# Layer-norm statistics from H by mean-and-variance instructions, and row maxima spread with a one-column stationary operand

## The chip, the cores and the metric

The kernel runs on one core of a Trainium2 chip. The metric is the device time of one execution in microseconds (us); the median of three runs is given. A core has five engines with instruction streams of their own that meet at semaphores: PE (TensorE, with its weight loads shown as PEld), DVE (VectorE), ACT (ScalarE), POOL (GpSimd) and SP (SyncE, which issues the DMAs here).

## The reference, cut to what matters

32 sequences of 512 tokens, 64 features each, go through an embedding and four residual layers. Each layer takes the layer norm of the residual stream `h`:

```python
def _layernorm(x, axis=-1, eps=1e-05):
    m = jnp.mean(x, axis=axis, keepdims=True)
    v = jnp.var(x, axis=axis, keepdims=True)
    return (x - m) / jnp.sqrt(v + eps)
...
h = tok(x)                                   # token embedding + position embedding
h = h + attention0(_layernorm(h))            # softmax(q k^T / 8) x
h = h + routed_ffn(_layernorm(h))            # Wi, two expert layers with relu, Wo
h = h + attention1(_layernorm(h))            # with v and Wo
h = h + mixture_ffn(_layernorm(h))           # gate, top 2 of 8, gelu, down
```

## The kernel before, in words

The residual stream stays in SBUF as `H` [128 partitions, 32 sequences, NT = 4 tiles, 64 features]. One pass over the 32 sequences is made per layer, one sequence per step. The order of each engine's instructions is written out by hand: every engine has its own loop over the sequences (`sweep`, two steps per turn of the hardware loop; `sweep4`, four), with the first and last steps unrolled, and semaphores hold the engines together. Layers overlap at their seams: near the end of a layer the norms of the next one's first sequences are made.

The layer norm of a sequence is split. In the kernel before, DVE sums each row (`norm_sum`, L636); POOL turns the sums into negative means (`norm_centre`, L344) and adds these to `H`, giving `XC` (L350); DVE squares `XC` (L640), sums the squares (L642) and makes variance plus epsilon (L644, all in `norm_squares`); POOL raises this to -0.5 (`norm_scale`, L356), scales `XC` to `XN` (L363) and to `XS`, rounded for the fast matmul (L368), and writes the rounding rest (L371). PE then turns `XS` (`turn`, L960) and ACT copies the result to `X2` (L449). `XC`, `XS` and the statistics have two buffers, `XN` four. POOL's loop makes the centre of sequence i+4 and then the scale of i+3. On DVE the sum runs one sequence ahead of the squares (`sum_on` i+5, `squares_on` i+4).

Attention, one step: PE spreads the row maxima of sequence i over a row of PSUM (`spread_max`, L1026: four matmuls, each with a column of `nmax` broadcast to 128x128 as the stationary operand and an identity `IR` of 128 columns as the moving one), projects i+1 (L1002, L1003), turns i+2 (L960), makes scores (L1038, L1039), scores of i+1 for the maxima (L1013) and the products with the values (L1047). ACT reads row 0 of the spread alone (L492), copies the projection (`QH`, L477) and takes exponentials (L499). DVE makes the low part of the projection (`Q2`, L726), the first two maxima of i+1 (L732), finishes i-1 (L739, L741, and the add into `H`, L743), then the last two maxima, then squares and sum of the next norms.

Routed layer, one step: PE turns i+2 (L960), enters i+1 (L1108, L1109), leaves i-2 (`leave0`, L1133), turns i-3 back (L992) and makes the eight routed products (L1124). DVE adds i-3 back (L794), takes a sum, applies layer 1 of i-1 (`layer1`, L786), takes the squares and adds the experts' weights (L772).

Mixture, one step: PE's products (L1195, L1196, L1215) fill the step, with the gate's scores (L1172) and the turn of the masks (`turn_masks`, L1179); DVE sorts and chooses the gates (L825 to L851, with MAX8 in L833) and adds back (L794). A sum stands inside `gate_choose`, the squares after the add.

At the start, DVE makes one-hot rows (L629) for the embedding, and `first_norms` stands between them from the 24th on; PE multiplies these with the tables (L928, L930) and ACT copies them into `H` (L412).

Of the kernel before, what the change touches and what calls it, by code (L numbers as in the profile page):

```python
# [26 lines left out]
P = 128  # L27
# [13 lines left out]
CONSTS = 8  # L41
# [31 lines left out]
class NormSignals:  # L73


    def __init__(self, sem, tag):
        self.xh_done = sem(f"{tag}_xh_done")
        self.sqsum_ready = sem(f"{tag}_sqsum_ready")
        self.sum_ready = sem(f"{tag}_sum_ready")
        self.xc_ready = sem(f"{tag}_xc_ready")  # L80
        self.sq_ready = sem(f"{tag}_sq_ready")
# [94 lines left out]
def tower_kernel(nc, tokens, route, pack, experts, out):  # L176
# [3 lines left out]
    with ExitStack() as ctx:  # L180
# [32 lines left out]
        ninv = sb("ninv", [P, NT])  # L213
# [16 lines left out]
        stat = sb("stat", [P, 2, 4, NT])  # L230
        var = sb("var", [P, NT])
        XC = sb("XC", [P, 2, NT, D])
        SQ = sb("SQ", [P, NT, D])
# [46 lines left out]
        mean_done, sigma_done, xn_done = sem("mean_done"), sem("sigma_done"), sem("xn_done")  # L280
# [46 lines left out]
        def _(pool):  # L327
# [3 lines left out]
            pl.memset(ninv[:, :], -1.0 / D).then_inc(consts_set, 1)  # L331
# [9 lines left out]
            def norm_centre(s, before, phase, i, par):  # L341

                pool.wait_ge(s.sum_ready, i + 1)
                pl.tensor_tensor(stat[:, par, 1, :], stat[:, par, 0, :], ninv[:, :], ALU.mult).then_inc(mean_done, 1)  # L344
                pool.wait_ge(mean_done, phase * NSEQ + i + 1)
                if not known(i) or i >= 2:
                    pool.wait_ge(s.var_ready, i - 1)
                elif before is not None:
                    pool.wait_ge(before.var_ready, NSEQ - 1 + i)
                pl.tensor_tensor(XC[:, par, :, :], hb(i), over(stat[:, par, 1, :], D), ALU.add)\  # L350
                    .then_inc(s.xc_ready, 1)

            def norm_scale(s, before, phase, i, par, lane):

                pool.wait_ge(s.var_ready, i + 1)
                pl.tensor_tensor(stat[:, par, 3, :], stat[:, par, 2, :], half[:, :], ALU.pow).then_inc(sigma_done, 1)  # L356
                pool.wait_ge(sigma_done, phase * NSEQ + i + 1)
                if (s is a0 or s is a1) and (not known(i) or i >= 4):
# [3 lines left out]
                scale = over(stat[:, par, 3, :], D - 1)  # L362
                pl.tensor_tensor(XN[:, lane, :, 1:D], XC[:, par, :, 1:D], scale, ALU.mult).then_inc(xn_done, 1)  # L363
# [4 lines left out]
                pl.tensor_tensor(XS[:, par, :, 1:D], XC[:, par, :, 1:D], scale, ALU.mult).then_inc(s.xh_done, 1)  # L368
# [5 lines left out]
            def centre_on(s, before, after, phase, i, par):  # L374

                if has(i):
                    norm_centre(s, before, phase, i, par)
                elif after is not None:
                    norm_centre(after, s, phase + 1, i - NSEQ, par)

            def scale_on(s, before, after, phase, i, par, lane):
                if has(i):
                    norm_scale(s, before, phase, i, par, lane)
                elif after is not None:
                    norm_scale(after, s, phase + 1, i - NSEQ, par, lane)

            def norms(s, before, after, phase):
                def body(i, par, lane):
                    centre_on(s, before, after, phase, i + 4, par)
                    scale_on(s, before, after, phase, i + 3, 1 - par, (lane + 3) % 4)  # L390
# [4 lines left out]
            norm_centre(a0, None, 0, 0, 0)  # L395
            for i in range(3):
                norm_centre(a0, None, 0, i + 1, 1 - i % 2)
                norm_scale(a0, None, 0, i, i % 2, i)
# [168 lines left out]
        def _(dve):  # L567
# [140 lines left out]
            def sum_on(s, after, i, par):  # L708

                if has(i):  # L710
                    norm_sum(s, i, par)
                elif after is not None:
                    dve.wait_ge(s.h_done, i - NSEQ + 1)
                    norm_sum(after, i - NSEQ, par)
# [632 lines left out]
```

## Time and profile before

| | us |
|---|---|
| median of three runs | 981.36 |
| lowest and highest | 980.45, 982.9 |
| the profiled execution | 982.62 |
| its span in the profile | 980.8 |

The profile page gives each engine's busy time of the span: PE 917.0 us (93%), DVE 639.7 (65%), ACT 549.0 (56%), POOL 485.0 (49%). These are averages over stages that have different limits, so the rows below are taken stage by stage. In a timeline each line gives start and duration in us, engine, line of the kernel, operation, what it writes and reads, and in square brackets how long the engine had been idle before it and what ended that. A line with xN merges N instructions, and its duration is that of them all. Matmuls are pipelined, so the distance from one start to the next says more than a duration.

### The profile page before, as it was taken

The page shows a single profiled execution, that of the slowest core. Times are in us where ns is not written, and L with a number is a line of the kernel's source. Part 1 is how long each engine was busy: PE and PEld are TensorE (multiplying, and loading weights), DVE is VectorE, ACT ScalarE, POOL GpSimd, SP SyncE. Part 2 cuts the span into 40 slices and gives each one's busy share as a digit, 9 for nine tenths or more (in the row PEclk, how much of TensorE's full clock was granted, in tenths as well). Part 3 has the DMA queues.
Part 4 walks back from the last instruction along what each step waited for, and adds up shares of the span by engine and source line. Part 5 has one row for each costly group of instructions (what it writes and reads, how often), then busy time and mean ns, then how long its engine had stood idle before and what let it go on. Part 6 is the DMA issues. An engine that isn't in the chain of part 4 may idle for free.

```text
span 980.8 us, 20932 instructions
## 1 busy us (share of the span) xinstructions
PE 917.0 (93%) x6198; PEld 647.7 (66%) x6198; DVE 639.7 (65%) x1842; ACT 549.0 (56%) x1067; POOL 485.0 (49%) x780
## 2 busy tenths in 40 slices
PE   4879999999998888888999999998999999999998
PEld 3657676767665555555666676766777777777775
DVE  5766877777777888886777878785434444344331
ACT  2325565665655555554656565655566566655664
POOL 0064455554558888992545454545443434434310
PEclk9979999999999999999999999999999999999999
DMA  4000000000001222210000000000000000000000
GB/s 98 2 2 1 2 0 0 0 0 0 1 2 46 64 54 60 58 44 1 1 1 0 0 0 0 1 1 2 12 17 11 16 16 11 16 11 16 17 12 22
DMA packets 18991, 15.10 MB, mean 15 GB/s; under 512 B 5762, under 2 KB 18946, under 8 KB 18946
## 3 DMA queue, kind: packets, MB, share of 16 engines
q1 hardware_dynamic: 18946, 14.52, 5.4%
q8 instruction: 26, 0.43, 0.2%
q14 instruction: 19, 0.16, 0.0%
HBM read 10.32 MB, written 4.19 MB: 15 GB/s over the span
## 4 chain that ended last, share of the span: by engine, by line
PE 69%; POOL 12%; DVE 10%; issue 7%; DMA 1%; POOLq 0%; ACT 0%; DVEq 0%; SPq 0%
PE bank L1215 12%; PE bank L1047 9%; PE bank L1195 7%; PE bank L1196 6%; PE bank L1013 5%; PE bank L960 5%; DVE nmax L732 4%; POOL stat L356 4%; PE bank L1038 4%; PE bank L1039 4%; PE bank L1026 3%; PE bank L985 2%; POOL XN L363 2%; POOL XS L368 2%; POOL XS L371 2%
## 5 line engine op out<-in xcount | busy, mean ns | idle before, releaser
L732 DVE TENSOR_REDUCE nmax<-bank 128x1 fp32r<-128x512 f32 x256 | 170.2, 686 | 47.5 <-PE bank L1013 47.2
L344 POOL TENSOR_TENSOR stat<-stat,ninv 128x4 f32<-128x4 f32 x128 | 30.5, 238 | 309.9 <-DVE stat L636 309.9
L356 POOL TENSOR_TENSOR stat<-stat,half 128x4 f32<-128x4 f32 x128 | 134.2, 1048 | 97.0 <-DVE stat L644 94.4
L499 ACT ACTIVATE PT<-bank 128x512 f32<-128x512 f32 x256 | 146.0, 596 | 60.7 <-PE bank L1039 55.5
L548 ACT ACTIVATE PT<-bank 128x512 f32<-128x512 f32 x256 | 132.5, 604 | 12.4 <-PE bank L1196 12.2
L1047 PE MATMUL bank<-PT,XN 128*64 128x256 f32 x1024 | 124.6, 385 | 0.0
L1215 PE MATMUL bank<-PT,W 128*64 128x256 f32 x1024 | 124.4, 385 | 0.0
L471 ACT ACTIVATE OT<-bank 128x256 f32<-128x256 f32 x96 | 36.8, 384 | 156.1 <-PE bank L1047 104.8
L449 ACT ACTIVATE X<-bank 128x512 fp32r<-128x512 f32 x128 | 76.2, 595 | 73.2 <-PE bank L960 73.2
L1013 PE MATMUL bank<-X,QH 128*128 128x512 f32 x256 | 108.3, 425 | 8.1 <-DVE nmax L732 1.4
L1038 PE MATMUL bank<-QH,X 128*128 128x512 f32 x256 | 112.8, 441 | 0.4 <-ACT Q L492 0.4
L1195 PE MATMUL bank<-X,WH 128*128 128x512 f32 x256 | 108.6, 424 | 0.8 <-ACT K L539 0.8
L1196 PE MATMUL bank<-K,WL 80*128 80x512 f32 x256 | 102.9, 402 | 0.0
L371 POOL TENSOR_TENSOR XS<-XN,XS 128x252 fp32r<-128x252 f32 x128 | 93.7, 732 | 18.3
L960 PE MATMUL bank<-W,XS 128*128 128x128 f32 x512 | 81.5, 282 | 22.4 <-POOL XS L371 22.4
L1039 PE MATMUL bank<-Q,X 128*128 128x512 f32 x256 | 101.1, 395 | 0.0
L1047 PEld LDWEIGHTS bank<-PT,XN 128*64 128x64 f32 x1024 | 67.8, 136 | 43.3 <-ACT PT L499 15.5
L960 PEld LDWEIGHTS bank<-W,XS 128*128 128x128 f32 x512 | 59.8, 142 | 55.3 <-POOL XS L371 24.1
L1215 PEld LDWEIGHTS bank<-PT,W 128*64 128x64 f32 x1024 | 68.1, 136 | 34.0 <-issue 5.0
L350 POOL TENSOR_TENSOR XC<-H,stat 128x256 f32<-128x256 f32 x128 | 79.0, 617 | 20.0 <-POOL stat L344 16.3
L363 POOL TENSOR_TENSOR XN<-XC,stat 128x252 f32<-128x252 f32 x128 | 77.6, 607 | 10.8 <-POOL stat L356 1.6
L794 DVE TENSOR_TENSOR H<-H,bank 128x256 f32 (+1 forms) x64 | 27.0, 421 | 84.6 <-PE bank L992 84.5
(138 smaller groups left out, 1646.6 us busy)
## 6 DMA issues: line engine op xcount, KB each, us to landing
WR<-experts SPq DMA_DIRECT2D x64, 129.0 KB, 2.0
out<-H SPq DMA_DIRECT2D x32, 128.0 KB, 1.7
W<-pack SPq DMA_DIRECT2D x5, 252.5 KB, 4.0
W<-pack SPq DMA_DIRECT2D x1, 251.5 KB, 4.7
W<-pack SPq DMA_DIRECT2D x1, 243.0 KB, 5.7
tk<-tokens SPq DMA_DIRECT2D x1, 64.0 KB, 4.5
route_sb<-route SPq DMA_DIRECT2D x1, 0.2 KB
```

Source lines behind the costliest of these rows:

```text
L356: pl.tensor_tensor(stat[:, par, 3, :], stat[:, par, 2, :], half[:, :], ALU.pow).then_inc(sigma_done, 1)
L499: sc_.activation(PT[:, par, kt, :], bank[4 + kt % 2][:, :], ACT.Exp, scale=SCALE).then_inc(s.e_ready, 1)
L548: sc_.activation(G[:, e, :], bank[UP[e % 4]][:, :], ACT.Gelu).then_inc(f1.gelu_ready, 1)
L732: v.tensor_reduce(nmax[:, par, t:t + 1], bank[2 + t % 2][:, :], axis=AX, op=ALU.max, negate=True).then_inc(s.max_ready, 1)
L960: last = nc.tensor.transpose(bank[0][:, t * P:(t + 1) * P], f32(XS[:, par, t, :]), w("ident"))
L1013: mm(bank[2 + t % 2][:, :], QH[:, par, t * P:(t + 1) * P], X2[:, par, :], start=True, stop=True).then_inc(s.s_ps, 1)
L1038: mm(o, X2[:, par, cols], QH[:, par, :], start=True, stop=False)
L1039: mm(o, X2[:, par, cols], Q2[:, par, :], start=False, stop=True).then_inc(s.st_ps, 1)
L1047: last = mm(bank[6][h * D:(h + 1) * D, 0:HALF], XN[:, lane, kt, :], PT[:, par, kt, h * HALF:(h + 1) * HALF], start=(kt == 0), stop=(kt == ...
L1195: mm(o, WH[:, a:a + HID], X2[:, par, :], start=True, stop=False)
L1196: mm(o, WL[0:D + 2 * NEXP1, a:a + HID], K2[0:D + 2 * NEXP1, par, :], start=False, stop=True)\
L1215: last = mm(bank[5 + par][h * D:(h + 1) * D, 0:HALF], w2[:, e, :], G[:, e, h * HALF:(h + 1) * HALF], start=False, stop=(e == NEXP1 - 1))
```

## The change

Mean and variance are taken by DVE straight from `H`: four `bn_stats` (one per tile of 64 features, six values each) and four `bn_aggr` that make mean and variance of these, then epsilon (set by a memset) is added. `moments` and `moments_end` stand together, one sequence nearer than the sum was, and without a wait for POOL's `XC` of the same sequence; a wait for the `XC` of two sequences earlier takes its place. POOL's mean product goes; its norm is one block per sequence (power, subtraction, two scalings, rest), and `XC` has one buffer. In the attention the statistics still stand behind the maxima; in the routed layer all of them stand ahead of `layer1`; in the mixture the four `bn_stats` stand where the sum stood, and the end after the add. `spread_max` loads one column of `nmax` and writes one row of PSUM.

```diff
-            pl.memset(ninv[:, :], -1.0 / D).then_inc(consts_set, 1)
...
-            def norm_centre(s, before, phase, i, par):
-
-                pool.wait_ge(s.sum_ready, i + 1)
-                pl.tensor_tensor(stat[:, par, 1, :], stat[:, par, 0, :], ninv[:, :], ALU.mult).then_inc(mean_done, 1)
-                pool.wait_ge(mean_done, phase * NSEQ + i + 1)
...
-                pl.tensor_tensor(XC[:, par, :, :], hb(i), over(stat[:, par, 1, :], D), ALU.add)\
-                    .then_inc(s.xc_ready, 1)
-
-            def norm_scale(s, before, phase, i, par, lane):
+            def norm(s, before, phase, i, par, lane):
 
                 pool.wait_ge(s.var_ready, i + 1)
-                pl.tensor_tensor(stat[:, par, 3, :], stat[:, par, 2, :], half[:, :], ALU.pow).then_inc(sigma_done, 1)
+                pl.tensor_tensor(rstd[:, :], VE[:, par, :], half[:, :], ALU.pow).then_inc(sigma_done, 1)
+                pl.tensor_tensor(XC[:, :, 1:D], H[:, bass.ds(i, 1), :, 1:D].rearrange("p a t d -> p (a t) d"),
+                                 over(MV[:, par, :, 0], D - 1), ALU.subtract).then_inc(s.xc_ready, 1)
                 pool.wait_ge(sigma_done, phase * NSEQ + i + 1)
+                pool.wait_ge(s.xc_ready, i + 1)
...
             def norms(s, before, after, phase):
                 def body(i, par, lane):
-                    centre_on(s, before, after, phase, i + 4, par)
-                    scale_on(s, before, after, phase, i + 3, 1 - par, (lane + 3) % 4)
+                    norm_on(s, before, after, phase, i + 3, 1 - par, (lane + 3) % 4)
...
-            def norm_sum(s, i, par):
-                v.tensor_reduce(stat[:, par, 0, :], hb(i), axis=AX, op=ALU.add).then_inc(s.sum_ready, 1)
-
-            def norm_squares(s, i, par):
-                dve.wait_ge(s.xc_ready, i + 1)
-                v.tensor_tensor(SQ[:, :, :], XC[:, par, :, :], XC[:, par, :, :], ALU.mult).then_inc(s.sq_ready, 1)
-                dve.wait_ge(s.sq_ready, i + 1)
-                v.tensor_reduce(var[:, :], SQ[:, :, :], axis=AX, op=ALU.add).then_inc(s.sqsum_ready, 1)
-                dve.wait_ge(s.sqsum_ready, i + 1)
-                v.tensor_scalar(stat[:, par, 2, :], var[:, :], 1.0 / D, EPS, ALU.mult, ALU.add)\
-                    .then_inc(s.var_ready, 1)
+            def moments(s, i, par):
+
+                for t in range(NT):
+                    ins = v.bn_stats(ST[:, par, t, :], H[:, bass.ds(i, 1), t, :].rearrange("p a d -> p (a d)"))
+                ins.then_inc(s.stats_ready, 1)
+
+            def moments_end(s, before, i, par):
+                dve.wait_ge(s.stats_ready, i + 1)
+                if not known(i) or i >= 2:
+                    dve.wait_ge(s.xc_ready, i - 1)
+                elif before is not None:
+                    dve.wait_ge(before.xc_ready, NSEQ - 1 + i)
+                v.memset(VE[:, par, :], EPS)
+                for t in range(NT):
+                    ins = v.bn_aggr(MV[:, par, t, :], ST[:, par, t, :])
+                ins.then_inc(s.pair_ready, 1)
+                dve.wait_ge(s.pair_ready, i + 1)
+                v.tensor_tensor(VE[:, par, :], VE[:, par, :], MV[:, par, :, 1], ALU.add).then_inc(s.var_ready, 1)
 
             def first_norms(s, i):
 
-                par = i % 2
                 dve.wait_ge(h0_ready, i + 1)
-                norm_sum(s, i, par)
-                if i >= 1:
-                    norm_squares(s, i - 1, 1 - par)
-                if i == 3:
-                    norm_sum(s, 4, 0)
-                    norm_squares(s, 3, 1)
+                moments(s, i, i % 2)
+                moments_end(s, None, i, i % 2)
...
-                    squares_on(s, after, i + 4, par)
-                    sum_on(s, after, i + 5, 1 - par)
+                    moments_on(s, after, i + 4, par)
+                    moments_end_on(s, before, after, i + 4, par)
...
-                sum_on(f0, a1, i + 5, 1 - par)
+                moments_on(f0, a1, i + 4, par)
+                moments_end_on(f0, a0, a1, i + 4, par)
                 if not known(i) or i >= 1:
                     layer1(i - 1, 1 - par)
-                squares_on(f0, a1, i + 4, par)
...
-                    gate_choose(i + 1, lambda: sum_on(f1, None, i + 5, 1 - par))
+                    gate_choose(i + 1, lambda: moments_on(f1, None, i + 4, par))
                     gate_masks(i + 1)
                 if not known(i) or i >= 1:
                     add_back(f1, i - 1)
-                squares_on(f1, None, i + 4, par)
+                moments_end_on(f1, a1, None, i + 4, par)
...
-                        last = mm(bank[7][:, t * P:(t + 1) * P], nmax[:, par, t:t + 1].to_broadcast([P, P]),
+                        last = mm(bank[7][0:1, t * P:(t + 1) * P], nmax[:, par, t:t + 1],
                                   IR[:, :], start=True, stop=True)
```

## Rows read from the trace of the kernel before

**Rows 1.** Busy time by stage (PE, PEld, DVE, ACT, POOL; then granted clock, DMA).

```profile
65.20:298.50 233.30, 227.96 (x1351) 160.28 (x1348) 176.78 (x383) 138.15 (x259) 118.96 (x195) 0.98 0.00 1
298.50:445.00 146.50, 122.55 (x645) 80.91 (x645) 121.88 (x289) 76.53 (x160) 130.83 (x197) 1.00 0.21 54
...
675.00:980.80 305.80, 300.72 (x2040) 217.08 (x2040) 119.10 (x684) 180.68 (x351) 106.61 (x171) 0.99 0.04 14
```

**Rows 2.** Timeline of POOL in the routed layer, one norm.

```profile
341.95 0.38 POOL L344 TENSOR_TENSOR stat<-stat,ninv 128x4 f32<-128x4 f32 x1
342.51 0.61 POOL L350 TENSOR_TENSOR XC<-H,stat 128x256 f32<-128x256 f32 x1 [0.18 <-POOL stat L344]
343.23 1.12 POOL L356 TENSOR_TENSOR stat<-stat,half 128x4 f32<-128x4 f32 x1
...
346.42 0.38 POOL L344 TENSOR_TENSOR stat<-stat,ninv 128x4 f32<-128x4 f32 x1
```

**Rows 3.** Timeline of PE in the routed layer, the turns of two steps.

```profile
342.05 0.66 PE L960 MATMUL bank<-W,XS 128*128 128x128 f32 x4 [0.49 <-POOL XS L371]
...
346.52 0.66 PE L960 MATMUL bank<-W,XS 128*128 128x128 f32 x4 [0.67 <-POOL XS L371]
```

**Rows 4.** Timeline of DVE in the routed layer, same step.

```profile
344.29 0.42 DVE L794 TENSOR_TENSOR H<-H,bank 128x256 f32 x1 [0.47 <-PE bank L992]
...
345.82 0.92 DVE L640 TENSOR_TENSOR SQ<-XC 128x256 f32<-128x256 f32 x1
```

**Rows 5.** Timeline of DVE in the first attention, one step.

```profile
178.88 0.42 DVE L640 TENSOR_TENSOR SQ<-XC 128x256 f32<-128x256 f32 x1
...
180.87 0.69 DVE L726 TENSOR_TENSOR Q<-bank,QH 128x512 fp32r<-128x512 f32 x1 [0.54 <-ACT QH L477]
...
184.38 0.43 DVE L743 TENSOR_TENSOR H<-H,ON 128x256 f32 x1
```

**Rows 6.** Timeline of PE in the first attention, same step.

```profile
179.03 0.66 PE L1026 MATMUL bank<-IR,nmax 128*128 128x128 f32 x4
179.52 0.44 PE L1002 MATMUL bank<-X,AH 128*128 128x512 f32 x1
179.81 0.40 PE L1003 MATMUL bank<-X,AL 128*128 128x512 f32 x1
180.04 0.60 PE L960 MATMUL bank<-W,XS 128*128 128x128 f32 x4
```

**Rows 7.** Timeline at the end of the embedding, DVE and PE.

```profile
62.17 0.42 DVE L640 TENSOR_TENSOR SQ<-XC 128x256 f32<-128x256 f32 x1 [1.40 <-POOL XC L350]
...
63.98 0.34 PE L928 MATMUL bank<-T,OH 128*128 128x64 bf16 x3 [4.04 <-DVE OH L629]
```

**Rows 8.** Busy time and granted clock in slices of 2 us, first and last of six.

```profile
64.00:66.00 2.00, 2.00 (x26) 1.90 (x27) 0.00 (x0) 0.38 (x1) 1.78 (x4) 0.50 0.00 0
...
74.00:76.00 2.00, 2.00 (x6) 1.53 (x5) 0.33 (x2) 1.03 (x2) 0.00 (x0) 0.50 0.00 0
```

**Rows 9.** Timeline of DVE in the mixture, the gate's MAX8.

```profile
746.18 0.36 DVE L833 MAX8 top<-g 128x8 f32<-128x8 f32 x4
```

**Rows 10.** Groups of instructions (busy us, mean ns; idle before): loads and reduce.

```profile
L1047 PEld LDWEIGHTS bank<-PT,XN 128*64 128x64 f32 x1024 | 67.8, 136 | 43.3 <-ACT PT L499 15.5
...
L642 DVE TENSOR_REDUCE var<-SQ 128x4 f32<-128x256 f32 x128 | 53.8, 420 | 4.4
...
L1026 PEld LDWEIGHTS bank<-IR,nmax 128*128 128x128 f32 x256 | 33.9, 191 | 28.5 <-DVE nmax L732 23.0 <-issue 5.4
```

**Rows 11.** Timeline of POOL in the first attention.

```profile
183.78 0.73 POOL L371 TENSOR_TENSOR XS<-XN,XS 128x252 fp32r<-128x252 f32 x1
```

**Rows 12.** Timeline of PE in the mixture, the gate's scores.

```profile
744.82 0.51 PE L1172 MATMUL bank<-GHL,X 128*128 128x16 f32 x4
745.26 1.08 PE L1215 MATMUL bank<-PT,W 128*64 128x256 f32 x8
```

**Rows 13.** Waits (waiting engine and line, releaser: us in total, times, longest).

```profile
PE bank L1179 <- DVE MK L851: 1.2, 2, 0.6
```

More of the change, by code:

```diff
@@ L40 @@
 CENTRE, LOWER, FUSE, FUSED, NORM = 8, 15, 17, 20, 24
-CONSTS = 8
+CONSTS = 7
 HIGHS, LOWS = 5, 6
@@ L77, in __init__ @@
         self.xh_done = sem(f"{tag}_xh_done")
-        self.sqsum_ready = sem(f"{tag}_sqsum_ready")
-        self.sum_ready = sem(f"{tag}_sum_ready")
+        self.stats_ready = sem(f"{tag}_stats_ready")
+        self.pair_ready = sem(f"{tag}_pair_ready")
         self.xc_ready = sem(f"{tag}_xc_ready")
-        self.sq_ready = sem(f"{tag}_sq_ready")
         self.var_ready = sem(f"{tag}_var_ready")
@@ L212, in tower_kernel @@
         half = sb("half", [P, NT])
-        ninv = sb("ninv", [P, NT])
+        rstd = sb("rstd", [P, NT])
         route_sb = sb("route_sb", [1, NSEQ * NG], I32)
@@ L228, in tower_kernel @@
         OP = sb("OP", [P, 2, SEQ], BF16)
[L230 to L233, printed above, removed]
+        ST = sb("ST", [P, 2, NT, 6])
+        VE = sb("VE", [P, 2, NT])
+        MV = sb("MV", [P, 2, NT, 2])
+        XC = sb("XC", [P, NT, D])
         XN = sb("XN", [P, 4, NT, D])
@@ L279, in tower_kernel @@
         dve_chain, gate_chain = sem("dve_chain"), sem("gate_chain")
-        mean_done, sigma_done, xn_done = sem("mean_done"), sem("sigma_done"), sem("xn_done")
+        sigma_done, xn_done = sem("sigma_done"), sem("xn_done")
         consts_set, ids_ready, pos_ready, parts_ready, prod_ready, fused_ready, prod_read = (
@@ L361, in norm_scale @@
                     pool.wait_ge(before.o_ps, NSEQ - 3 + i)
-                scale = over(stat[:, par, 3, :], D - 1)
-                pl.tensor_tensor(XN[:, lane, :, 1:D], XC[:, par, :, 1:D], scale, ALU.mult).then_inc(xn_done, 1)
+                scale = over(rstd[:, :], D - 1)
+                pl.tensor_tensor(XN[:, lane, :, 1:D], XC[:, :, 1:D], scale, ALU.mult).then_inc(xn_done, 1)
                 if not known(i) or i >= 2:
@@ L367, in norm_scale @@
                     pool.wait_ge(before.xt_ready, NSEQ - 1 + i)
-                pl.tensor_tensor(XS[:, par, :, 1:D], XC[:, par, :, 1:D], scale, ALU.mult).then_inc(s.xh_done, 1)
+                pl.tensor_tensor(XS[:, par, :, 1:D], XC[:, :, 1:D], scale, ALU.mult).then_inc(s.xh_done, 1)
                 pool.wait_ge(xn_done, phase * NSEQ + i + 1)
@@ L372, in norm_scale, with norm_on @@
                                  ALU.subtract).then_inc(s.xs_ready, 1)
-            def centre_on(s, before, after, phase, i, par):
+            def norm_on(s, before, after, phase, i, par, lane):
                 if has(i):
-                    norm_centre(s, before, phase, i, par)
+                    norm(s, before, phase, i, par, lane)
                 elif after is not None:
[L379 to L385, printed above, removed]
+                    norm(after, s, phase + 1, i - NSEQ, par, lane)
             def norms(s, before, after, phase):
                 def body(i, par, lane):
-                    centre_on(s, before, after, phase, i + 4, par)
-                    scale_on(s, before, after, phase, i + 3, 1 - par, (lane + 3) % 4)
+                    norm_on(s, before, after, phase, i + 3, 1 - par, (lane + 3) % 4)
                 sweep4(pool, body)
-            norm_centre(a0, None, 0, 0, 0)
             for i in range(3):
-                norm_centre(a0, None, 0, i + 1, 1 - i % 2)
-                norm_scale(a0, None, 0, i, i % 2, i)
+                norm(a0, None, 0, i, i % 2, i)
             norms(a0, None, f0, 0)
@@ L706, in _, with moments_on, moments_end_on, attention @@
                     first_norms(a0, (i - NORM) // 2)
-            def sum_on(s, after, i, par):
+            def moments_on(s, after, i, par):
                 if has(i):
-                    norm_sum(s, i, par)
+                    moments(s, i, par)
                 elif after is not None:
                     dve.wait_ge(s.h_done, i - NSEQ + 1)
-                    norm_sum(after, i - NSEQ, par)
-            def squares_on(s, after, i, par):
+                    moments(after, i - NSEQ, par)
+            def moments_end_on(s, before, after, i, par):
                 if has(i):
-                    norm_squares(s, i, par)
+                    moments_end(s, before, i, par)
                 elif after is not None:
-                    norm_squares(after, i - NSEQ, par)
-            def attention(s, after, base, meanwhile):
+                    moments_end(after, s, i - NSEQ, par)
+            def attention(s, before, after, base, meanwhile):
                 def low_parts(i, par):
@@ L773, in experts_of @@
                 ins.then_inc(f0.wc_ready, 1)
-            attention(a0, f0, count[0], lambda: experts_of(0, 0))
+            attention(a0, None, f0, count[0], lambda: experts_of(0, 0))
             base = count[0] + 2 * NSEQ
@@ L868, in first_gate @@
                 gate_masks(0)
-            attention(a1, f1, base, first_gate)
+            attention(a1, f0, f1, base, first_gate)
             def ffn1(i, par):
```

4 lines of the change are left out of this document (removed).

## The prediction

> **What bounds the kernel now.** I read the stages first, then inside each stage the engine that the others wait for. [rows 1] cuts the span: first attention, routed layer, mixture (the second attention runs the first one's code). In the attention and in the mixture PE is busy for 98% of the stage. In the routed layer it is not: PE has 122.55 us of 146.5, POOL 130.83. Each stage handles 32 sequences, so a change counts where it shortens the period of one sequence in its own stage.
>
> Routed layer: POOL's timeline [rows 2] shows one norm from its mean product (L344, 341.95) to the next (346.42): a period of 4.47 us with no wait but on itself. PE [rows 3] starts its turn L960 at 342.05 and the next at 346.52, after 0.67 idle that XS of POOL's L371 ended. So POOL sets the pace, and PE alone needs 4.47 - 0.67 = 3.80. DVE [rows 4] loses time to POOL: the squares L640 take 0.92 there and 0.42 in the attention [rows 5]. It reads as a DVE operation with two SBUF inputs that waits out the POOL operation it meets.
>
> Attention: PE's matmuls stand close [rows 6]: the four of spread_max start at 179.03, L1002 follows at 179.52, L1003 at 179.81. DVE has room: after the maxima its statistics start at 178.88, and Q (L726) at 180.87, having waited 0.54 for ACT [rows 5].
>
> Start: inside the embedding DVE waits 1.40 us for POOL's XC; PE stands idle for 4.04 us until DVE's one-hot [rows 7], and then its granted clock is 0.50, the 1.2 GHz level, in six slices of 2 us [rows 8].
>
> **The change, part by part.**
>
> *POOL.* L344 goes, and with it the step from L344 to L350: 342.51 - 341.95 = 0.56 us a norm [rows 2]. The subtraction stays, now between pow and XN. New period 4.47 - 0.56 = 3.91. POOL also loses its lead: it centred one sequence ahead, and now its first step, pow, waits for the finished variance.
>
> *Statistics on DVE.* Out go sum, squares, reduce and tensor_scalar; in come four bn_stats of 64 elements, a memset, four bn_aggr of 6 and a 4-element add. The trace has no bn operation. Nearest rows: four MAX8 of 8 elements take 0.36 together [rows 9], 0.07 apart and 0.15 for the last; a reduce of 256 takes 0.42 [rows 10]. On the line between, 64 elements take 0.21 alone, about 0.13 apart. So bn_stats 3 x 0.13 + 0.21 = 0.60, bn_aggr 0.36 as MAX8, memset 0.06, add 0.17, some 0.1 for the two waits on itself: 1.3 us. Low bound 1.1 (all as MAX8); if nothing overlaps 4 x 0.21 + 4 x 0.15 + 0.33 = 1.8; high bound, each as a 256-element reduce, 8 x 0.42 + 0.33 = 3.7. The old four take about 1.4 back to back (three at 0.42, one at 0.17). I take 1.3, nearest to MAX8 by size.
>
> The Trainium skill (VectorE: DVE Perf Modes, the section on the TRN2 errata) says that SBUF-source instructions pay a fixed cost each, which speaks against many small ones; by its table's 58 cycles the ten would take 0.9 us, by the 150 that it calls measured 1.9, both estimates from that page. The four MAX8 side with the small figure.
>
> *In the attention* this is hidden: the cover is DVE's idle time before Q, 0.54 us. A longer statistic would first touch L743, with two SBUF inputs, which stands ahead of the last two maxima and so of PE's next spread. It starts 184.38 - 178.88 = 5.50 after the statistics [rows 5], 5.35 with the shorter spread below. POOL's last subtraction L371 starts at 183.78 and takes 0.73 [rows 11]. New: POOL needs about 3.8 from the variance to the end of L371, so it ends at 1.3 + 3.8 = 5.1, clear by a little. With statistics of over some 1.65 us L743 waits. Cost taken: 0.
>
> *spread_max.* Its loads now have one column. Load time goes by columns: 191 ns for 128, 136 for 64 [rows 10], so on a line about 82 for one. That loads set the pace of short matmuls, not the columns moved, shows in the mixture: four that move 16 columns need 745.26 - 744.82 = 0.44 [rows 12], near the 0.49 of the four spreads with 128 [rows 6]. With the loads out of the way the 128 columns remain: a 512-column matmul takes 180.04 - 179.81 = 0.23 [rows 6], so 0.06 each, 0.24 for four. Gain at most 0.25 a sequence; but the full load of L1002 then has only a short matmul to hide behind, which gives some 0.1 back. A loss is not excluded, since PE changes shape once more: L1026 already follows a 64-column product and costs 0.05 more than the four of the mixture, so I bound it at 0.05. Taken: 0.15, of the ends -0.05 and 0.25 nearer to the second, by the rows on loads. ACT's copy of the row, Q and the maxima hang behind the spread, so the whole loop shifts: 64 x 0.15 = **9.6 us**.
>
> *Routed layer.* With POOL at 3.91 and PE at 3.80 the closed loop counts too: from PE's turn at 342.05 to DVE's add_back at 344.29 2.24 us [rows 3, 4], add_back 0.34, statistics 1.3, POOL 3.8, a handover 0.1: 7.8 us for two bodies, 3.9 each. DVE's own share: 121.88 of 146.5 us [rows 1] are 3.7 a body, and it loses the stall of L640. Three limits at 3.8 to 3.9; I take 4.0 for their jitter, in the 30 bodies in which PE turns a sequence of this layer: 30 x 0.47 = **14.1 us**; ends 0 (the period stays) and 20 (PE's 3.80). The statistics move ahead of layer1 and delay it by about 1 us; the cover is that PE comes to its result only in the next body's leave0, after most of its 3.80, and beyond that PE would wait. On POOL's new first wait, for the variance, all of the norm is queued; it's in the loop above.
>
> *Start.* Statistics among the one-hots: old five sums at 0.33, four rests at about 1.05 and the wait of 1.40, 7.25 us; new 4 x 1.2 = 4.8. The last one-hot comes 2.5 us sooner and PE's gap shrinks from 4.04 to 1.5. The granted clock may then not fall; in the 12 us at 0.50 at most 4 us could come back, as PE also waits for maxima there. I take 1.5 of that: **4.0 us**, ends 2.5 and 6.5.
>
> *Mixture.* PE is the bound (300.72 of 305.8 [rows 1]). In the gate four bn_stats stand where one sum stood, about 0.2 longer; the cover is PE's stream of products ahead of turn_masks, which has waited for the masks only twice, 1.2 us in all [rows 13]. If it were gone, each body would lose 0.2: 6 us. Cost 0. No DMA is moved, and SP's queue is not touched.
>
> Sum: 9.6 + 14.1 + 4.0 = 27.7. The profiled execution took 982.62 (span 980.8 and 1.8 around it), 1.26 above the median 981.36 of the runs. 982.6 - 27.7 - 1.3 = **953.6 us**.
>
> **Rivals.**
> 1. *Statistics don't overlap* (1.8 us). L743 waits about 0.15, which eats the spread's gain; the loop is 8.3, the routed period 4.15 (-9.6), the start -3: 969. For: many small instructions with waits; against: MAX8 [rows 9]. The 150 cycles of the Trainium skill's page above would mean this case.
> 2. *The short load gains nothing*: 963. For: one more change of shape; against: the 0.05 above. The Trainium skill (TensorEngine Tiling (Array Packing), Key Properties) says that changing the tiling mode drains TensorE; by that rule this case is the likelier.
> 3. *Routed layer at 4.3*, by stalls between DVE and POOL and the closed loop: 5 us instead of 14, so 963.
> 4. *Slower: the statistics are dear*, 0.3 us an instruction, 2.65 in all. Routed: DVE 3.7 less the old 1.9 (with stalls) plus 2.65, 0.2 of stall and some 0.25 of its wait for PE (0.47 now [rows 4]) is 4.9, +0.45 x 30 = 14; attention: L743 waits 0.25 and the spread gives 0.15, +6; start -1: 1000. It decides from about 2.0 us (0.22 an instruction), where the terms cancel. For: the bound of 3.7; against: both nearest rows lie under 0.22 at 64 elements.
> 5. *Nothing*: what POOL saves turns up as another wait and the load was hidden: 980.
>
> **Numbers.** Forecast 0.42, rival 1 0.15, rival 2 0.18, rival 3 0.12, rival 4 0.09, rival 5 0.04. All good ends together give 981.4 - 16 - 20 - 6.5 = 939 and rival 1 ends at 969, so the range is 940 to 971; rivals 4 and 5 and some tails lie outside. A measurement tells about 0.3% (3 us) from no change: faster 0.42 + 0.15 + 0.18 + 0.12 = 0.87, same 0.04, slower 0.09.
>
> **What would show it.** Right: turns L960 4.0 apart in the routed layer; spread to L1002 near 0.34 instead of 0.49, and an attention period 0.15 shorter; bn_stats about 0.13 apart; no wait of 1.40 and a PE gap of 1.5 at the start; the mixture's period unchanged. Wrong: bn_stats or bn_aggr above 0.22 each, L743 held by L371, L1026 still 0.11 apart, or a DVE without idle time in the routed layer.

## The result and the profile after

The changed kernel takes 946.33 us (median of 4, 945.69 to 946.68) against 980.90 us of the kernel before (median of 4, 978.98 to 982.90): a ratio of 0.9647, with a 95% interval of 0.9626 to 0.9667. The forecast was 953.6 us in a range of 940 to 971.

The page of the changed kernel gives its span and the busy time of each engine:

```profile
span 944.9 us, 21905 instructions
PE 894.8 (95%) x6198; PEld 627.7 (66%) x6198; DVE 601.0 (64%) x2610; ACT 544.1 (58%) x1067; POOL 453.8 (48%) x651
```

Busy time by stage (PE, PEld, DVE, ACT, POOL; then granted clock, DMA) answers to [rows 1]. In the order of the lines: first attention, routed layer, second attention, mixture.

```profile
59.50:282.00 222.50, 216.48 (x1377) 150.62 (x1375) 168.73 (x577) 136.11 (x260) 114.66 (x165) 0.99 0.00 1
282.00:421.00 139.00, 123.65 (x654) 81.30 (x650) 119.28 (x487) 76.72 (x161) 121.92 (x165) 1.00 0.22 58
421.00:640.00 219.00, 214.66 (x1332) 149.46 (x1334) 166.17 (x567) 133.51 (x254) 107.93 (x155) 0.98 0.00 1
640.00:944.90 304.90, 299.61 (x2050) 216.28 (x2046) 104.74 (x864) 180.93 (x352) 100.97 (x145) 1.00 0.04 14
```

To see where the time went I took the same marks from both traces (the first product of values, the first turn of the routed layer that waits for POOL, the last turn of that layer, the first values of the second attention, the first product of the mixture's values, the end) and subtracted:

| stretch | before, us | after, us | difference | forecast |
|---|---|---|---|---|
| to the first values | 78.32 | 71.87 | -6.45 | -4.0 |
| first attention from there | 223.80 | 214.20 | -9.60 | -4.8 |
| routed layer | 133.86 | 123.07 | -10.79 | -14.1 |
| seam to the second attention | 19.06 | 20.78 | +1.72 | 0 |
| second attention | 229.39 | 219.41 | -9.98 | -4.8 |
| mixture | 296.37 | 295.57 | -0.80 | 0 |
| sum | | | -35.9 | -27.7 |

So the attention gave twice what was forecast, the start more, and the routed layer less. Of the second attention's 9.98 us, 1.8 lie behind its steps: the time from the first values product of its last sequence to the first one of the mixture is 12.02 us before and 10.20 after. There the granted clock falls in the kernel before and not in the changed one (640 to 650 us, 1.00 throughout); the kernel before in a slice of 4 us:

```profile
676.00:680.00 4.00, 3.04 (x11) 2.34 (x12) 0.98 (x4) 3.06 (x4) 2.16 (x4) 0.70 0.00 0
```

**Attention.** The timeline of DVE, PE and POOL through one step, to the next addition to H, answers to [rows 5, 6]:

```profile
160.07 0.43 DVE L724 TENSOR_TENSOR H<-H,ON 128x256 f32 x1
160.41 1.28 DVE L713 TENSOR_REDUCE nmax<-bank 128x1 fp32r<-128x512 f32 x2
161.61 0.59 DVE L617 BATCH_NORM_STATS2 ST<-H 128x6 f32 x4
161.75 0.40 PE L1007 MATMUL bank<-IR,nmax 128*1 128x128 f32 x4
161.99 0.45 PE L983 MATMUL bank<-X,AH 128*128 128x512 f32 x1
162.25 0.17 DVE L628 BATCH_NORM_AGGREGATE MV<-ST 128x2 f32<-128x6 f32 x1
162.27 0.40 PE L984 MATMUL bank<-X,AL 128*128 128x512 f32 x1
162.34 0.28 DVE L628 BATCH_NORM_AGGREGATE MV<-ST 128x2 f32<-128x6 f32 x3
162.66 0.17 DVE L631 TENSOR_TENSOR VE<-VE,MV 128x4 f32<-128x4 f32 x1
163.34 0.69 DVE L707 TENSOR_TENSOR Q<-bank,QH 128x512 fp32r<-128x512 f32 x1 [0.51 <-ACT QH L456]
165.93 0.72 POOL L360 TENSOR_TENSOR XS<-XN,XS 128x252 fp32r<-128x252 f32 x1
166.82 0.42 DVE L724 TENSOR_TENSOR H<-H,ON 128x256 f32 x1
```

The four spreads now start 0.24 us ahead of the product behind them (161.75 to 161.99; 0.49 before), and that product's own distance to the next is the same as before (161.99 to 162.27: 0.28; 0.29 before). The statistics run from 161.61 to 162.83, 1.22 us, and VectorE still waits 0.51 ahead of Q: they are covered. The addition to H (L724) takes 0.43 and 0.42, so GpSimd does not hold it: its last subtraction (L360) ends at 166.65, ahead of the addition. The steady step fell from 7.07 to 6.78 us.

**Routed layer.** The timeline of POOL, PE and DVE through one step answers to [rows 2 to 4]:

```profile
351.22 0.34 DVE L631 TENSOR_TENSOR VE<-VE,MV 128x4 f32<-128x4 f32 x1
351.48 0.86 DVE L767 TENSOR_SCALAR F<-bank,WC 128x256 f32<-128x256 f32 x2
351.59 0.66 PE L941 MATMUL bank<-W,XS 128*128 128x128 f32 x4 [0.32 <-POOL XS L360]
351.64 1.01 POOL L342 TENSOR_TENSOR rstd<-VE,half 128x4 f32<-128x4 f32 x1
352.58 1.18 DVE L753 TENSOR_TENSOR WC<-WR,WS 128x258 f32<-128x258 f32 x2 [0.24 <-DVE F L767]
352.61 0.87 POOL L343 TENSOR_TENSOR XC<-H,MV 128x252 f32<-128x252 f32 x1
353.81 0.42 DVE L775 TENSOR_TENSOR H<-H,bank 128x256 f32 x1
355.71 0.66 PE L941 MATMUL bank<-W,XS 128*128 128x128 f32 x4 [0.31 <-POOL XS L360]
```

The turns are 4.12 us apart (before, a repeating 4.30, 4.47, 4.47, 4.82, 4.51 in the mean). The one wait of VectorE that stands in brackets is for itself: the sum of the experts' weights (L753) needs the bias and maximum (L767) that went out just ahead of it, and waits 0.24. Its wait for PE ahead of the addition to H (0.47 in [rows 4]) is gone. L753 takes 1.18 where it meets GpSimd's subtraction (L343), which takes 0.87 itself where it needs 0.61. VectorE is never idle for another engine here, and the chain of waits lies on it alone: it has become the bound.

**Start.** The timeline shows the end of PE's gap, and two slices of 4 us the granted clock behind it ([rows 7, 8]):

```profile
60.48 0.26 PE L909 MATMUL bank<-T,OH 128*128 128x64 bf16 x3 [0.67 <-DVE OH L608]
```

```profile
63.00:67.00 4.00, 2.45 (x12) 1.27 (x11) 2.81 (x5) 0.61 (x2) 3.49 (x6) 0.93 0.00 0
67.00:71.00 4.00, 4.00 (x15) 3.22 (x13) 1.69 (x3) 2.33 (x4) 0.00 (x0) 0.64 0.01 4
```

PE's gap is 0.67 us in place of 4.04, and the clock falls later and for a shorter time: 0.93 and 0.64 in the two slices, with 1.00 ahead of and behind them, are 3.4 us at the 1.2 GHz level, where before it stood for at least 12 us. The last one-hot starts at 59.67 in place of 63.17, 3.5 us sooner; the other 2.95 of the 6.45 us arise between it and the first values (12.20 us in place of 15.15).

**Seam.** Near the end of the routed layer PE waits for VectorE:

```profile
412.48 0.60 DVE L631 TENSOR_TENSOR VE<-VE,MV 128x4 f32<-128x4 f32 x1
413.93 0.65 PE L1114 MATMUL bank<-F,W 128*64 128x256 f32 x4 [1.10 <-DVE F L767]
```

The products that leave the layer (L1114) wait 1.10 us for L767. There the statistics of the next stage stand ahead of it, and their last addition L631 takes 0.60 in place of 0.16. Behind that the granted clock is low in two slices of 4 us (0.55 and 0.59; before in one, 0.61). How the +1.72 splits between the wait and the clock was not tried; with the end of the statistics behind layer1 (an experiment below) the seam is back at 18.64 us.

### The profile page after: what moved, and what is told of

It reads as the page before. It is cut to its first block, busy times and chain, and to the rows that moved or that the text cites. A ratio compares the mean times of both kernels' runs of the same rounds, so it can differ in the third digit from the quotient of the medians.

```text
span 944.9 us, 21905 instructions
## 1 busy us (share of the span) xinstructions
PE 894.8 (95%) x6198; PEld 627.7 (66%) x6198; DVE 601.0 (64%) x2610; ACT 544.1 (58%) x1067; POOL 453.8 (48%) x651
## 4 chain that ended last, share of the span: by engine, by line
PE 76%; DVE 17%; issue 3%; POOL 2%; DVEq 1%; DMA 1%; ACT 0%; SPq 0%; POOLq 0%
PE bank L1196 13%; PE bank L1028 13%; PE bank L1176 7%; PE bank L994 7%; PE bank L1177 6%; DVE nmax L713 5%; PE bank L941 5%; PE bank L1019 5%; PE bank L1020 5%; PE bank L966 3%; PE bank L1007 2%; DVE WC L753 2%; DVE F L767 2%; PE bank L983 2%; DVE ST L617 2%
## 5 line engine op out<-in xcount | busy, mean ns | idle before, releaser
L342 POOL TENSOR_TENSOR rstd<-VE,half 128x4 f32<-128x4 f32 x128 | 129.4, 1011 | 414.8 <-DVE VE L631 389.9
L360 POOL TENSOR_TENSOR XS<-XN,XS 128x252 fp32r<-128x252 f32 x128 | 92.4, 722 | 18.4
L352 POOL TENSOR_TENSOR XN<-XC,rstd 128x252 f32<-128x252 f32 x128 | 77.6, 606 | 18.5 <-POOL XC L343 2.2
L343 POOL TENSOR_TENSOR XC<-H,MV 128x252 f32<-128x252 f32 x128 | 84.9, 664 | 0.0
L806 DVE TENSOR_REDUCE g<-bank 128x32 f32<-128x64 f32 x32 | 7.2, 224 | 117.3 <-PE bank L1153 117.3
L617 DVE BATCH_NORM_STATS2 ST<-H 128x6 f32 (+1 forms) x512 | 76.5, 211 | 3.6 <-DVE top L819 1.8
```

The source lines that it names most:

```text
L342: pl.tensor_tensor(rstd[:, :], VE[:, par, :], half[:, :], ALU.pow).then_inc(sigma_done, 1)
```

## The experiments

Theory A at this point: the shorter loads alone give the attention its 0.28 us a step; the statistics give the start and the routed layer. Four kernels ran first, each compared with the kernel before on the same chip (982.09 us).

**One-column spread alone**, an edit of the kernel before:

```
-  mm(bank[7][:, t * P:(t + 1) * P], nmax[:, par, t:t + 1].to_broadcast([P, P]), ...
+  mm(bank[7][0:1, t * P:(t + 1) * P], nmax[:, par, t:t + 1], ...
```

> The kernel before with the one-column spread alone; the statistics stay on GpSimd. Theory A (the four short loads own the whole gain of both attention stages, and own it alone): the step of attention goes from about 7.06 us to about 6.78, so 64 steps give 18 us, the routed layer keeps its step of 4.47, the start its 78.3 us to the first values product: about 963 us. Rival B (the prediction's size, 0.15 us a step; the rest of what attention gained came from GpSimd's freed time): the step is about 6.91 and the time about 971. Rival C (the spread gives nothing, the gain is that of the statistics): 979 to 982.

Measured: 980.54 us, ratio 0.9966 (0.9943 to 0.9989). Single executions lie in two groups that the granted clock tells apart: 973.1 to 976.4 at a mean of 0.989 to 0.995, and 980.5 to 981.6 at 0.983 to 0.984; the profiled one took 974.39. In its trace the attention's step is 7.05 us, so theory A and B both fall, and C is right in the time, though not in its reason: the statistics do not own the gain either, as the next experiment shows. At one clock, 0.984, the kernel before took 982.5 to 984.4 us, so the one-column spread is worth some 2.5 us by itself. The clock is worth more. The profiled execution has the same gap at the start as the kernel before, but then some 7 us at the 1.2 GHz level (0.57 over 8 us) in place of at least 12, and its first values come at 75.28, 3.0 us sooner (one short spread lies ahead of them). The end of that gap, the slice with the clock, then the timeline of one step:

```profile
64.00 0.34 PE L928 MATMUL bank<-T,OH 128*128 128x64 bf16 x3 [4.04 <-DVE OH L629]
61.00:69.00 8.00, 4.65 (x33) 3.31 (x33) 3.38 (x7) 1.58 (x3) 7.40 (x13) 0.57 0.00 0
...
179.87 0.72 POOL L371 TENSOR_TENSOR XS<-XN,XS 128x252 fp32r<-128x252 f32 x1
180.21 0.67 DVE L743 TENSOR_TENSOR H<-H,ON 128x256 f32 x1
180.80 1.27 DVE L732 TENSOR_REDUCE nmax<-bank 128x1 fp32r<-128x512 f32 x2
182.21 0.40 PE L1026 MATMUL bank<-IR,nmax 128*1 128x128 f32 x4 [0.27 <-DVE nmax L732]
```

The spread is as short as in the changed kernel, but it waits 0.27 for the maxima. They are late since the addition to H took 0.67 in place of 0.42: GpSimd's last subtraction runs until 180.59, 0.38 into it. In the kernel before, that overlap was 0.14 in the mean and the addition took 0.45. PE came forward by 0.25 and ran the addition into GpSimd, which gave the 0.25 back. The Trainium skill (SBUF — State Buffer, SBUF: two separate sides) says that a VectorE operation with two SBUF inputs and a GpSimd operation that reads SBUF exclude each other for a whole instruction; the trace agrees, since the addition ends 0.29 us behind GpSimd's end.

**Statistics alone**, an edit of the changed kernel, as all that follow:

```
-  mm(bank[7][0:1, t * P:(t + 1) * P], nmax[:, par, t:t + 1], ...
+  mm(bank[7][:, t * P:(t + 1) * P], nmax[:, par, t:t + 1].to_broadcast([P, P]), ...
```

> The changed kernel with the old 128-column spread put back; the statistics stay on VectorE. Theory A: attention is back at a step of about 7.05 us, the start keeps its 6.4 us and the routed layer its 10.8, the seam gives 1.7 back: about 964 us. Rival B (attention gains from the statistics too, about 0.13 us a step): a step of 6.92 and 956. Rival C: attention keeps 6.78 and the time is 946.

Measured: 963.23 us, ratio 0.9804 (0.9785 to 0.9824), a step of 7.05 us; first values at 72.06 and the routed layer's turns 4.12 apart, as in the changed kernel. Theory A's numbers hold: without the short spread the statistics give the attention next to nothing (7.05 in place of 7.07). The chain of waits (start, us, what) has the spread at its old length:

```profile
179.31 0.66 PE bank L1007 x4
179.96 0.28 PE bank L983
```

So in the attention neither part gives more than some 0.03 us a step alone, and with the new statistics in place the short spread gives 963.23 - 946.33 = 16.9 us. Two limits lay at the same 7.05 us: TensorE's own stream, and a loop over VectorE and GpSimd.

**The wait at the start put back**, behind the statistics in first_norms:

```
+                if i == 3:
+                    dve.wait_ge(s.xs_ready, 3)
```

> The changed kernel with one wait put back at the start: behind the fourth sequence's statistics VectorE waits for GpSimd's third normalisation, as it did before on a buffer. Theory A (the start gained from the wait, 1.4 us, and from the clock, which had fallen to its lower level behind the idle stretch it made): TensorE waits about 3 to 4 us for a one-hot again, the granted clock is low for some 10 us behind it, and the first values product comes at about 78 us in place of 71.9: about 952.5. Rival B (the wait alone): first values at about 74 to 75, and 949. Rival C (other work hides it, and the start gained because the sums and squares left GpSimd): within 1 us of the changed kernel.

Measured: 953.05 us, ratio 0.9696 (0.9673 to 0.9719), 6.7 more than the changed kernel; first values at 76.66, 4.8 later. Timeline, then busy time and clock in two slices:

```profile
61.95 0.75 DVE L608 TENSOR_SCALAR OH<-bank,W 128x512 bf16<-128x512 f32 x1 [3.33 <-POOL XS L360]
62.76 0.34 PE L911 MATMUL bank<-T,OH 128*128 128x64 bf16 x3 [4.08 <-DVE OH L608]
```

```profile
63.00:75.00 12.00, 10.86 (x51) 7.78 (x49) 4.65 (x7) 3.96 (x7) 2.38 (x4) 0.50 0.00 1
...
646.00:650.00 4.00, 2.43 (x11) 1.88 (x12) 2.47 (x17) 2.38 (x4) 2.99 (x5) 0.84 0.00 0
650.00:654.00 4.00, 4.00 (x16) 3.26 (x15) 1.16 (x9) 2.96 (x6) 0.00 (x0) 0.73 0.00 0
```

The wait is not the one of the kernel before: there VectorE waited 1.40 for the XC of the same sequence [rows 7], here 3.33 for a later step of GpSimd. PE's gap, 4.08 against 4.04, is alike, and with it comes the 1.2 GHz level for the whole of 63 to 75 us. The last one-hot starts 2.3 us later (61.95 against 59.67) and the first values come 4.8 later; the other 2.5 us arose in the stretch at the low clock. (The one-hot ahead of the wait starts 1.1 us sooner here than in the changed kernel, 56.08 against 57.22, so the wait itself cost 3.4.) Of the 6.4 us between the two profiled executions, 1.6 lie behind the second attention, where here the clock falls once more (0.84 and 0.73), as in the kernel before; the changed kernel keeps 1.00 at this seam. So theory A holds at the start, and its time came with the help of a fall of the clock that it did not name.

**Statistics twice in the attention.**

```
+                    for t in range(NT):
+                        v.bn_stats(ST2[:, par, t, :], H[:, bass.ds(i, 1), t, :].rearrange(...))
```

> The changed kernel with the four mean-and-variance instructions of attention made twice, the second time into a buffer that nobody reads: 0.52 to 0.59 us more of VectorE in each of 64 steps, 0.55 x 64 = 35 us of work. Theory A (VectorE has slack ahead of the query difference, 0.4 to 0.6 us, so the statistics are hidden): the step grows by 0 to 0.1 us, 946 to 953. Rival B (the step of attention turns on VectorE's chain already, so each microsecond counts): 0.55 us a step, about 981. The slack is about as long as the added work, so a result in between measures it.

Measured: 953.85 us, ratio 0.9702 (0.9679 to 0.9726). The step is 6.87, +0.09 for 0.52 us more work, 5 to 6 us in all; of the rest, 2.7 us lie behind the second attention, where the clock falls as in the last experiment. The addition to H takes 0.42 to 0.70, as GpSimd's last instruction now ends 0.28 behind its start in the mean (0.12 ahead of it in the changed kernel). So the statistics of the changed kernel are hidden. The doubled ones end 0.33 us later in the step, not 0.52 (2.71 in place of 2.38 behind the end of the addition); 0.09 of that reached the step, so some 0.25 us were to spare. This is the loop again: GpSimd starts when the statistics end.

The new theory: the attention has a second loop, from VectorE's last maximum over statistics and GpSimd to the addition to H and the next maxima. With the old statistics it took the 7.05 us of the first experiment; 6.87 with the doubled ones, less the added 0.52, would make it about 6.3 in the changed kernel, which is what the next forecast takes. The next kernel lengthens it on GpSimd alone. It ran with three others, beside 982.12 us of the kernel before.

**GpSimd's part longer.**

```
+                if s is a0 or s is a1:
+                    for k in range(4):
+                        pl.tensor_tensor(idle[:, k, :], VE[:, par, :], half[:, :], ALU.mult)
                 pl.tensor_tensor(rstd[:, :], VE[:, par, :], half[:, :], ALU.pow)...
```

> The changed kernel with four small GpSimd products (128 x 4, into a buffer that nobody reads, 0.20 us each) ahead of the power in the two attention stages only: GpSimd's part of a normalisation is 0.8 to 0.9 us longer, as it was before by its mean (0.37 us with its wait) and by the later start. TensorE's and VectorE's own work is the changed kernel's. Theory A (a second loop limits attention: VectorE's last maximum, the statistics, GpSimd's five or six instructions, VectorE's addition of the output to H, which GpSimd's last instruction holds, the next two maxima; it took 7.05 us with the old statistics and takes about 6.3 with the new): the loop comes to 6.3 + 0.85 = about 7.15, the addition to H takes 0.6 to 0.7 us in place of 0.42, and the time rises by 0.3 to 0.4 x 64 = 19 to 26 us, to 965 to 972. Rival B (GpSimd's length is of no matter in attention, where it is busy for half of the step): 946 to 947, the addition at 0.42.

Measured: 966.57 us, ratio 0.9849 (0.9828 to 0.9870), +20.2, with a step of 7.13 us where the loop was forecast at 7.15. TensorE's instructions are the changed kernel's. GpSimd's last subtraction and the addition, in the timeline:

```profile
183.41 0.72 POOL L364 TENSOR_TENSOR XS<-XN,XS 128x252 fp32r<-128x252 f32 x1
183.81 0.60 DVE L728 TENSOR_TENSOR H<-H,ON 128x256 f32 x1
184.34 1.27 DVE L717 TENSOR_REDUCE nmax<-bank 128x1 fp32r<-128x512 f32 x2
```

The addition takes 0.59 to 0.94, more than the forecast 0.6 to 0.7. Theory A holds: GpSimd is idle for half of the span, and its length counts because it is in a loop, not because it is busy.

The traces also give the loop directly. A held addition ends 0.28 us behind GpSimd's last subtraction. So the loop is the time from the end of one addition to the end of GpSimd's next last subtraction, and 0.28. Means over 21 steps of the first attention, in us:

| kernel | GpSimd's part | loop | step |
|---|---|---|---|
| before | 4.11 | 7.03 | 7.06 |
| one-column spread alone | 4.10 | 7.03 | 7.03 |
| statistics alone | 3.78 | 6.52 | 7.02 |
| changed | 3.78 | 6.52 | 6.77 |
| statistics twice | 3.78 | 6.85 | 6.86 |
| GpSimd's part longer | 4.38 | 7.12 | 7.12 |

PE's stream takes 7.02 with the long spread and 6.77 with the short one. In every row the step is the longer of stream and loop, to 0.03. The changed kernel's loop is 6.52, not 6.3, and the four products made GpSimd's part longer by 0.60, not 0.85: the forecast of 7.15 was right by luck, as the two errors cancel.

**A 64-column spread.**

```
+  mm(bank[7][0:D, t * P:(t + 1) * P], nmax[:, par, t:t + 1].to_broadcast([P, D]), ...
```

> The changed kernel with the maxima spread by a 64-column operand in place of one column: the same rows are then written 64 times. Theory A (the four loads set the pace of the spread, each by its columns: 128 columns took 0.60 us on the chain, one column takes 0.33 to 0.40): the spread takes 0.42 to 0.48 us, the step grows by 0.05 to 0.1 us, 949 to 953. Rival B (any load below 128 columns hides behind the products): within 1.5 us of the changed kernel. Rival C (what costs is a change of the operand's size between products, so that one column should have cost, and 64 costs the same): also within 1.5 us, but then the values products, which use 64 columns just ahead of the spread, would run on into it without the gap that stands there with one column.

Measured: 950.22 us, ratio 0.9684 (0.9664 to 0.9704), a step of 6.84: the time and the step of theory A. In its chain of waits:

```profile
181.78 0.39 PE bank L1007 x4
182.17 0.28 PE bank L983
```

In the same view the four spreads take 0.66 with 128 columns (the second experiment), 0.39 with 64 and 0.33 with one (in the changed kernel); their loads take 189, 136 and 82 ns. The distances from start to start (medians over 62 steps) say where. With one column all four are 0.06. With 64, three of the four are 0.06 as well, and only the first is longer, 0.109 in place of 0.058: by 51 ns, about what one load takes longer (54). With 128 the first is 0.16 and the others are 0.11. So the loads set the pace of all four products at 128 columns alone. At 64 one load shows and the others hide, which is rival B's mechanism for three of the four; theory A is right in the size, not in its reason. Rival C falls: from the last product with the values to the first spread it is 0.32 with 128 columns, with 64 and with one.

**The end of the statistics later (routed layer).**

```
                 moments_on(f0, a1, i + 4, par)
-                moments_end_on(f0, a0, a1, i + 4, par)
                 if not known(i) or i >= 1:
                     layer1(i - 1, 1 - par)
+                moments_end_on(f0, a0, a1, i + 4, par)
```

> The changed kernel with the second half of the statistics (the aggregation and the added constant) moved behind the first layer's bias and maximum in the routed layer. Theory A (VectorE's queue sets the step): the moved 0.7 us cover the 0.24 us wait for the bias and maximum, the statistics' own waits lie behind other work, and the step falls by up to 0.3 x 30: 937 to 943. Rival B (the loop over GpSimd sets the step, and GpSimd starts 0.8 us later): +0.2 to +0.4 a step, 952 to 958. In between, GpSimd's later start moves its collisions with VectorE and the two cancel: 944 to 948.

Measured: 949.48 us, ratio 0.9672 (0.9654 to 0.9691), 3.1 more. Neither theory's number came: the turns alternate between 3.97 and 4.63, 4.30 in the mean. VectorE's wait for itself is gone, and L753 takes 0.77, but the chain of waits now runs on GpSimd alone, which starts later and then waits:

```profile
341.35 0.66 PE L941 MATMUL bank<-W,XS 128*128 128x128 f32 x4 [0.79 <-POOL XS L360]
343.59 0.42 DVE L775 TENSOR_TENSOR H<-H,bank 128x256 f32 x1 [1.58 <-PE bank L973]
345.88 1.26 POOL L342 TENSOR_TENSOR rstd<-VE,half 128x4 f32<-128x4 f32 x1 [0.58 <-DVE VE L631]
```

VectorE was freed and the loop paid: with this order the loop over GpSimd takes 4.30 us. How long it is in the changed kernel, where the chain lies on VectorE, this run does not show. The routed layer lost 5.5 us and the seam behind it gave 2.1 back (18.64 in place of 20.78), since L767 no longer stands behind the end of the statistics.

**The addition to H later (routed layer).**

```
             def ffn0(i, par):
-                if not known(i) or i >= 3:
-                    add_back(f0, i - 3)
                 moments_on(f0, a1, i + 4, par)
                 moments_end_on(f0, a0, a1, i + 4, par)
                 if not known(i) or i >= 1:
                     layer1(i - 1, 1 - par)
+                if not known(i) or i >= 3:
+                    add_back(f0, i - 3)
```

> The changed kernel with one step of VectorE's order in the routed layer moved: the addition of the layer's output to H stands behind the first layer's bias and maximum, in place of ahead of the statistics. Theory A (VectorE's queue sets the routed layer's step of 4.10 us: its own work, two instructions held by GpSimd and 0.24 us in which it waits for its own bias and maximum before the sum of the experts' weights): the addition covers that wait and the step falls to 3.85 to 3.95, 30 x 0.15 to 0.25 = 5 to 8 us less: 938 to 942. Rival B (the step is set by the loop from statistics over GpSimd and TensorE back to the addition): the addition comes later, so 0 to +6 us: 946 to 952.

Measured: 936.27 us, ratio 0.9542 (0.9523 to 0.9560): theory A and more, and a kernel that beats both, 10.1 us under the changed one. The same instructions in the timeline:

```profile
350.55 0.41 DVE L775 TENSOR_TENSOR H<-H,bank 128x256 f32 x1
350.88 0.76 DVE L753 TENSOR_TENSOR WC<-WR,WS 128x258 f32<-128x258 f32 x2
351.38 0.73 POOL L343 TENSOR_TENSOR XC<-H,MV 128x252 f32<-128x252 f32 x1
353.48 0.88 DVE L767 TENSOR_SCALAR F<-bank,WC 128x256 f32<-128x256 f32 x2 [0.59 <-PE bank L1105]
```

The addition fills VectorE's wait for its own result, L753 now starts ahead of GpSimd's subtraction and is not held by it (0.76 in place of 1.18; the subtraction takes 0.73 in place of 0.87), and VectorE now waits 0.59 for PE. The turns come 3.78 us apart in the mean, and the chain of waits in this stage is all PE: it is at the 3.80 that the forecast read from [rows 3] as PE's own need. By the marks, 8.7 us come from the routed layer and 1.6 from the seam behind it. How the 0.34 us a step splits between the covered wait and the shortened L753 was not tried.

## Why the prediction was right and wrong

Right: the sign, the range, and the mechanisms of the start, of GpSimd's shorter norm and of the mixture. Wrong in the mechanism: what the statistics do for the attention. Wrong by 7.3 us in the time: the attention was sized at half, the start at two thirds and the routed layer a third too high. That these errors partly cancel is luck.

- *Statistics.* The four bn_stats take 0.59 us (forecast 0.60; 211 ns for a single one, 0.13 apart, as the line between MAX8 and the reduce gave), and the block 1.22 (1.3). Rivals 1 and 4 fall with it. The Trainium skill (VectorE: DVE Perf Modes, the section on the TRN2 errata) has 58 cycles in its table and 150 as measured, in the forecast's estimates from that page 0.9 and 1.9 us; the trace lies between, nearer to the first.
- *Hidden in the attention:* right, and so was the margin: GpSimd was forecast to be clear of the addition "by a little", and it ends 0.12 us ahead in the mean. The step that failed is "Cost taken: 0" together with "so the whole loop shifts: 64 x 0.15". It did not work out the same loop for the old statistics, which is 7.03 us and as long as PE's stream. So the margin is the gain: with the old statistics the spread gives some 0.03 us a step (first experiment), and the two together give 0.28.
- *spread_max.* The term of 0.15 us was mis-sized; it measured 0.26 (16.9 us over 64 steps, with the new statistics) to 0.29 (7.07 less 6.78). The step that failed is that the full load of L1002 "gives some 0.1 back": the distance behind it stayed at 0.28, and no cost of one more change of shape appears in the 0.24 us of the four. Rival 2 falls. The Trainium skill (TensorEngine Tiling (Array Packing), Key Properties) would have a change of the tiling mode drain TensorE; no run here shows a drain at this place: the distance ahead of the first spread is 0.32 with 128 columns, with 64 and with one.
- *Routed layer.* GpSimd's shortened norm was right, and 4.0 was the forecast against 4.12. The step that failed is "DVE's own share ... 3.7 a body": it left out the 0.24 us wait of L753 for L767, which the squares used to fill, and the collision of L753 with the subtraction in its new place. This is rival 3's mechanism, at a third of its size (its 4.3 would have given 5 us). One of the forecast's own signs of being wrong, a VectorE without idle time here, came true in part: it waits for no other engine.
- *Start.* The wait of 1.40 went as forecast, and PE's gap shrank to 0.67 (forecast 1.5). 6.45 us is the good end of its range (6.5). The last one-hot came 3.5 us sooner (forecast 2.5). The clock's part came out larger than the 1.5 taken: about 2.5 us by the experiment with the wait put back. It is not a fixed price: the first experiment's profiled execution had the old gap and lost 3 us less behind it than the kernel before.
- *Seam:* not in the forecast. "The statistics move ahead of layer1 and delay it by about 1 us" was covered inside the layer, but at its end PE has nothing left to cover it: +1.7, the clock's part in it included, and gone where the end of the statistics stands behind layer1.
- *Mixture:* unchanged within 0.8 us, as forecast.

## What to carry over

When two limits lie at the same period, each part of a change looks worthless alone; follow the loop through every engine, one that is half idle included, before a part is dropped or credited. When an instruction is moved or removed, look at its neighbours on its own queue: what waited behind its back (here the experts' sum for the bias and maximum) comes to light. Read the order of a queue for both things, self-waits and meetings with another engine's instructions: here moving one addition was worth 10 us.

## What the runs showed of the hardware

- The load of a one-column stationary operand still takes 82 ns (64 columns 136, 128 columns 189): about 0.85 ns a column on top of some 81. Among products of 128 moving columns, 0.06 us from start to start, a load of 64 columns showed in one distance of four; loads of 128 set a pace of 0.11.
- An addition with two SBUF inputs that meets a GpSimd subtraction is longer by the overlap less about 0.13 us: 0.68 at an overlap of 0.39, 0.77 at 0.49, 0.42 below 0.1. Both sides lose: GpSimd's subtraction took 0.87 in place of 0.61 in the routed layer.
- A gap of 4 us on PE near 60 us was followed by 12 us or more at the 1.2 GHz level in two kernels and by 7 in a third, one of 0.67 by a shorter fall that came later. Behind the second attention the clock fell in the kernel before and in three of the experiments (statistics twice, the wait put back, GpSimd's part longer) and not in the changed kernel's profiled execution. So 2 to 3 us of a comparison can hang on the clock at one place, and single executions of one kernel lay up to 8.6 us apart (973.07 to 981.64).
